# Cross-attention and feed-forward on 8 cores: TensorE's graph stage in a new order with fewer fills, and three pieces of work moved between ScalarE and VectorE

**Profiler page.** The page is one execution under the profiler, slowest core; times in us unless marked ns, Lnnn a source line. Parts: engine busy times, 40 slices in busy tenths (PEclk is TensorE's granted clock), DMA queues, the critical chain, the costliest instruction groups (busy, mean ns, idle before and its releaser), DMA issues.

```text
span 59.7 us, 838 instructions; the slowest of 8 cores (57.7 to 59.7 us)
## 1 busy us (share of the span) xinstructions
PE 51.2 (86%) x242; PEld 24.7 (41%) x242; DVE 42.4 (71%) x89; ACT 41.6 (70%) x71; POOL 22.2 (37%) x46
## 2 busy tenths in 40 slices
PE   0999999985999999995999899599996999999400
PEld 0334457445464434323543443244541674444000
DVE  3236279508769938969889998999999989905400
ACT  1805928193299449799999998999998999900000
POOL 4540000778200005889246299000089993000000
PEclk9999999999999999999999999999999999999996
DMA  0689998999989999999999997100000000000431
GB/s 0 157 253 179 269 279 246 284 347 342 343 290 362 354 298 351 330 339 349 330 340 354 338 324 260 74 21 0 0 0 0 0 16 0 5 5 11 169 144 55
DMA packets 4332, 11.66 MB, mean 195 GB/s; under 512 B 481, under 2 KB 481, under 8 KB 4322
## 3 DMA queue, kind: packets, MB, share of 16 engines
q1 hardware_dynamic: 4176, 11.28, 59.4%
q10 hardware_dynamic: 146, 0.26, 1.2%
HBM read 11.02 MB, written 0.52 MB: 193 GB/s over the span
## 4 chain that ended last, share of the span: by engine, by line
PE 29%; ACT 25%; DVE 19%; DMA 15%; issue 3%; SPq 3%; DVEq 0%
DMA ctx<-in_ctxp 15%; PE bank_pair L776 12%; PE bank_pair L714 6%; DVE h_block_max L1133 6%; ACT w1q L901 5%; DVE w_sums L1052 4%; PE bank_pair L763 4%; ACT w2q L901 3%; PE bank_pair L708 3%; ACT hidden L875 3%; ACT w1q L906 3%; SPq L548 3%; DVE w1q L1129 3%; ACT x_squares L942 2%; ACT L856 2%
## 5 line engine op out<-in xcount | busy, mean ns | idle before, releaser
L671 PE MATMUL bank_pair<-clock_fill 128*128 128x512 bf16 x70 | 20.1, 426 | 1.4 <-DVE clock_fill L1183 1.4
L671 PEld LDWEIGHTS bank_pair<-clock_fill 128*128 128x128 bf16 x70 | 7.3, 109 | 9.3 <-issue 3.0
L1052 DVE TENSOR_REDUCE w_sums<-ff_raw 128x1 f32<-128x1024 f32 (+1 forms) x7 | 7.9, 1134 | 1.7 <-DMA ff_raw<-in_ff 1.6
L756 PE MATMUL bank_pair<-w1q,xqT 128*128 128x512 bf16 x32 | 7.2, 378 | 0.6 <-DVE w1q L1129 0.6
L714 PE MATMUL bank_pair<-w,hT 128*128 128x512 f32 x16 | 7.3, 597 | 0.0
L776 PE MATMUL bank_pair<-w2q,hqT 128*128 128x512 bf16 x32 | 7.2, 379 | 0.0
L629 POOL TENSOR_SCALAR w2q<-ff_raw,w_scale 128x1024 int16<-128x1024 f32 x3 | 3.6, 1224 | 6.3 <-DVE w_scale L1116 6.2
L901 ACT ACTIVATE w2q<-ff_raw 128x1024 bf16<-128x1024 f32 (+1 forms) x6 | 5.4, 906 | 0.0
L861 ACT ACTIVATE other_than_largest<-x_graph,top 128x512 bf16<-128x512 f32 x4 | 2.8, 720 | 3.6 <-DVE top L1029 3.6
L756 PEld LDWEIGHTS bank_pair<-w1q,xqT 128*128 128x128 bf16 x32 | 3.0, 97 | 4.6 <-issue 1.5
L1133 DVE TENSOR_REDUCE h_block_max<-hidden 128x1 f32<-128x1024 f32 x4 | 4.8, 1202 | 0.0
(11 more groups left out here) (110 smaller groups left out, 84.5 us busy)
## 6 DMA issues: line engine op xcount, KB each, us to landing
ff_raw<-in_ff SPq DMA_DIRECT2D x14, 512.0 KB, 15.5
w<-in_w SPq DMA_DIRECT2D x5, 256.0 KB, 10.6
x_graph<-in_x SPq DMA_DIRECT2D x4, 256.0 KB, 4.5
ff_raw<-in_ff SPq DMA_DIRECT2D x4, 256.0 KB, 15.7
ctx<-in_ctxp SPq DMA_DIRECT2D x1, 266.0 KB, 9.1
out<-result SPq DMA_DIRECT2D x1, 256.0 KB, 3.1
out<-result ACTq DMA_DIRECT2D x1, 256.0 KB, 2.9
b<-in_b ACTq DMA_DIRECT2D x1, 2.0 KB
```

Of the source, the lines that this page charges most:

```text
L671: nc.tensor.matmul(unused, fill[:, 0:P], fill[:], start=True, stop=True)
L756: last = nc.tensor.matmul(ps_1[t][f], xqT[:, t, kc, :], w1q[:, f, kc, :], start=(kc == 0), stop=(kc == KD - 1))
L1052: nc.vector.tensor_reduce(wsums[:, i, n:n + 1], stretch(raw, i, n), AX.X, ALU.add, apply_absolute_value=True).then_inc(summed[i], 1)
```

**Old kernel.**

| what | before |
|---|---|
| time, median of 3 runs | 61.16 us (60.92 to 63.37) |
| profiled execution | 61.01 us |
| its span, slowest core (core 7) | 59.7 us |
| spans of the other cores | 57.7 to 58.7 us |
| busy PE / DVE / ACT / POOL | 86% / 71% / 70% / 37% |
| granted TensorE clock, by core | 0.986 to 0.999 |

**Computes.**

```python
def gat_layer(x, adj, W, a_self, a_neigh, b):      # per graph; twice, 8 heads of 64
    feat = einsum('nf,hfo->hno', x, W)
    e = leaky_relu(self_term[:, :, None] + neigh_term[:, None, :], 0.2)
    e = e + -1e10 * (1.0 - adj)[None]
    return elu(softmax(e) @ feat + b)
...
def bitlinear(x, w):                               # int8 rows times ternary weights
    xs = 127 / max|x| per row;  ws = 1 / mean(|w|) over all of w
    return (round(x * xs) / xs) @ (clip(round(w * ws), -1, 1) / ws).T
...
x = x + gat(gat(ctx_512, layernorm(x)), layernorm(x))   # x 4x512x512, ctx 4x512x128
x = x + bitlinear(silu(bitlinear(layernorm(x), W1)), W2) # W1 2048x512, W2 512x2048
```

**Modification.** TensorE's list: the fills ahead of the first transposes go from 10 and 3 to 4 and 1, the second layer's bias for tile 0 comes ahead of them, two fills ahead of the last hop go; the proof's rows stand two products later; around the transposes of x and W1's total the fills go from 6, 9, 14 to 10, 4, 7 and 4. ScalarE copies its half of the hops ahead of four norms instead of behind them; it takes W1's second sum from VectorE; it rounds x's tile 1, then rounds a W1 piece, squares and copies, ahead of W2's first sum instead of behind it. W2's third sum goes from ScalarE to VectorE. VectorE's elu of tile 0 comes ahead of the proof, and the factor of x's tile 1 ahead of W1's scale.

```diff
--- before.py
+++ after.py
@@ -780,17 +780,16 @@
                 last.then_inc(f2[t], 1)
 
         pe.wait_ge(cols_set, 1)
-        keep_clock(10, bank[3])
+        keep_clock(4, bank[3])
+        bias_second(0)
+        keep_clock(1, bank[3])
         turn_other(0)
-        keep_clock(3, bank[3])
         turn_other(1)
         keep_clock(1, bank[3])
-        bias_second(0)
         hops_from(0)
         hops_from(1)
         keep_clock(1, bank[4])
         hops_from(2)
-        keep_clock(2, bank[4])
         hops_from(3)
         bias_second(1)
         turn_ctx(0)
@@ -805,20 +804,21 @@
         gat_second(0, 1)
         gat_second(0, 2)
         gat_second(0, 3)
-        proof_rows()
         gat_second(1, 0)
         gat_second(1, 1)
+        proof_rows()
         gat_second(1, 2)
         gat_second(1, 3)
-        keep_clock(6, bank[3])
+        keep_clock(10, bank[3])
         turn_x(0)
-        keep_clock(9, bank[3])
+        keep_clock(4, bank[3])
         weight_total(0)
-        keep_clock(14, bank[3])
+        keep_clock(7, bank[3])
         turn_x(1)
+        keep_clock(4, bank[3])
         hidden(0, 0)
+        hidden(0, 1)
         hidden(1, 1)
-        hidden(0, 1)
         hidden(1, 0)
         keep_clock(1, bank[3])
         hidden(0, 3)
@@ -826,7 +826,7 @@
         hidden(1, 2)
         hidden(0, 2)
         proof_read()
-        keep_clock(4, bank[1])
+        keep_clock(1, bank[1])
         weight_total(1)
         keep_clock(14, bank[1])
         turn_h(1, 0)
@@ -975,41 +975,41 @@
         row_squares(2)
         others(2)
         others(3)
+        copy_hops(1)
         norm_b0()
         norm_ctx()
         norm_a()
         norm_w0()
-        copy_hops(1)
         copy_y()
         exp_first(0)
         exp_first(1)
         exp_first(2)
         exp_first(3)
+        sum_piece(0, 1)
         norm_w1()
         exp_second(0)
         sum_piece(0, 3)
         sum_piece(0, 4)
+        exp_second(1)
         square_x(0)
-        exp_second(1)
         sum_piece(0, 5)
         sum_piece(0, 6)
         sum_piece(0, 7)
         act.wait_ge(warmed, 1)
         warm(ACT.Silu)
-        sum_piece(1, 0)
+        round_x(1)
         round_piece(0, 3)
-        round_x(1)
         square_x(1)
         copy_xT(1)
-        sum_piece(1, 2)
+        sum_piece(1, 0)
         round_piece(0, 7)
         silus(0, 0)
+        silus(1, 0)
         sum_piece(1, 4)
-        silus(1, 0)
         sum_piece(1, 5)
+        silus(1, 1)
         sum_piece(1, 7)
         sum_piece(1, 8)
-        silus(1, 1)
         silus(0, 1)
         round_piece(1, 3)
         round_h(1, 0)
@@ -1189,17 +1189,16 @@
         largest(2)
         largest(3)
         row_squares(1)
+        copy_hops(0)
         row_squares(3)
-        copy_hops(0)
         sum_piece(0, 0)
-        sum_piece(0, 1)
         elu_first(0)
         elu_first(1)
         elu_first(2)
         elu_first(3)
         sum_piece(0, 2)
+        elu_second(0)
         proof()
-        elu_second(0)
         add_attention(0)
         centre(0)
         largest_of_x(0)
@@ -1207,23 +1206,24 @@
         elu_second(1)
         add_attention(1)
         centre(1)
+        largest_of_x(1)
         sum_piece(0, 8)
-        largest_of_x(1)
+        factor_x(1)
         weight_scale(0)
         round_piece(0, 1)
         dequant_x(0)
         copy_xT(0)
-        factor_x(1)
         round_piece(0, 2)
         clip(0, 0)
         clip(0, 1)
         round_piece(0, 6)
         sum_piece(1, 1)
+        sum_piece(1, 2)
         absmax_of_norm(1)
         dequant_x(1)
         clip(0, 3)
+        clip(0, 2)
         sum_piece(1, 3)
-        clip(0, 2)
         hidden_max(0, 0)
         sum_piece(1, 6)
         hidden_max(1, 0)
```

**Forecast.** On core 7 it saw three successive limits: ctx's landing and ScalarE's norms, TensorE's fills before W1's total, then nearly full VectorE. The middle's 1.1 us gain, handed through, takes 61.0 to 59.9 us, range 59.2 to 60.8.

**After the run.** The kernel now needs 3.7% more time.

The kernel after takes 63.47 us in the median of 4 runs (63.01 to 64.06), the kernel before 62.27 us in the median of its 4 runs beside it (60.92 to 63.62). The ratio is 1.037, with a 95% interval of 1.024 to 1.050: slower by 3.7%, about 2.3 us. Forecast was 59.9 us.

What follows compares the result with a forecast made beforehand.

Steps and rivals of the forecast that it cites:

- The graph stage gains 1.4 us: Front, core 7: with ScalarE's copy ahead of the norms, both ctx halves run from 11.65 to about 13.8, some 1.4 us earlier.
- The verdict, GpSimd's rounding and x's transposes stay where they are: After the graph stage: proof's rows two products later cost 1.8 us, offsetting the earlier start; transposes stay near 27.49 us.
- Five fills fewer bring W1's total 1.1 us forward: TensorE behind x's first transposes: four fills instead of nine move W1's scale from 29.98 to about 28.9 us.
- VectorE's added sum is absorbed, its terms come to about zero: VectorE behind W1's scale: one more sum adds 1.13 us; the lost factor of x and some gaps remove about 1.1 us.
- The way to no gain: Late last W1 pieces keep the scale at 29.98; the added 1.2 us sum is only half absorbed, giving 61.6 us.
- The fills as a rival: Rival explanation from the follow-up experiments: the fewer fills on TensorE, through its clock, cause the loss; no chance given.

**Why the prediction was wrong.**

The main cause of the 3.7% loss is three moves in the fixed lists of the engines that put work on the way to the two weight scales. The proof's rows stand two products later on TensorE; VectorE takes over the third sum of W2; and ScalarE's third silu stands ahead of W2's last two sums. With all three put back and the rest of the change kept, the kernel took 59.65 us against 60.53 us of the kernel before, ratio 0.994 (0.986 to 1.002). What each costs is read from the traces, on the way from the first product with W1 of the graph layers to the last result, which took 38.05 us before and 40.91 us in the changed kernel. (The graph layers have a W1 of their own; where a scale or a total of W1 is meant, it is the feed-forward weight.) Put back singly, the proof's place shortens it by 1.61 us, the third W2 sum by 1.12 us, the silu by 0.81 us. Together they give 3.02 us, not the 3.54 us of the single ones added up, so part of what they take away is the same time.

- **The graph stage gains 1.4 us.** This step failed, and with it the next. It was read from core 7, the slowest of the profiled execution, where the operand ctx landed at 11.62 us and TensorE waited for a copy on ScalarE. On the other seven cores TensorE did not wait there, and over the cores the first product with W1 started at 16.16 instead of 16.39 us. In the five kernels run afterwards with the new graph stage it started at 15.66 to 16.07 us, in the one with the old order at 16.48; so the gain is 0.2 to 0.8 us, from one profile to another. The removed fills brought little for two reasons. Ahead of the first transposes TensorE is slow: a fill takes 0.43 us there, 0.22 us later, and two passes for the bias, moved into that time, took 2.07 us instead of 0.86 us, so the first transposes started at 5.71 instead of 5.62 us. And on six of the eight cores TensorE then waited 0.4 to 0.6 us ahead of the last hop for work on x's last tile. The landing of x's tiles is 11% of the chain of waits on the slowest core after; on the slowest core before it had no line.
- **The verdict, GpSimd's rounding and x's transposes stay where they are.** This step failed. The cost of the proof's later place, 1.8 us, was sized right (1.72 us measured), but it was set off against the 1.4 us that did not come. Between the proof and the rounding GpSimd's small steps took 0.5 us more as well, so the rounding started 2.2 us later against the first product with W1, and TensorE's wait for it grew from 0.73 to 2.06 us.
- **Five fills fewer bring W1's total 1.1 us forward.** Right in size: the transposes came 2.2 us later and the scale only 1.1 us later. The sign of the outcome turned because of the step before. The reason given beside it, that ScalarE's sums end about 1.0 us earlier, did not hold: on core 3 the last of W1's ended at 27.4 us, before at 27.3. In the changed kernel W1's total did not wait for them.
- **VectorE's added sum is absorbed, its terms come to about zero.** This step failed by more than any other: from W1's scale to the first scale of the hidden rows it took 16.34 us instead of 14.61 us, 1.73 us more. The sum itself costs 1.12 us, as forecast. The 1.1 us that were to absorb it, from the tile's factor and from gaps, were not there: on core 3 the factor took 0.26 us and the only gap 0.17 us, and the forecast itself called VectorE full almost without a gap. Another 0.83 us did go away, for a reason that the forecast did not have: a clip that took 1.51 us before took 0.68 us. In all about 1.25 us went away, so the 1.1 us came out near in size by luck. Against that stand the sum and three terms that were not counted: a rounding 0.87 us longer, the rounding ahead of it 0.26 us longer, and 0.72 us of idle time. The roundings and the idle time are two waits between engines.
- The first wait is between VectorE and GpSimd. Both round pieces of W1. Before, VectorE's rounding of piece 6 was over 0.4 us before GpSimd's next began. In the changed kernel it started 0.1 us behind it and took 1.61 us instead of 0.74 us. With that rounding moved behind the two sums, and nothing else changed, it took 0.74 us again and the way was 0.86 us shorter. The trace of the kernel before already held such a meeting, in the clip: it began 0.15 us behind a rounding of GpSimd and took 1.51 us, where the other clips of W1 took 0.68 us. The Trainium skill, SBUF — State Buffer, "SBUF: two separate sides", says of the port pair that the two engines share that it is "an **exclusive lock**, not a bandwidth split": of a GpSimd instruction and a VectorE instruction that uses the pair, the one that starts first holds it to its end. With that the trace agrees: the rounding stretched by 0.87 us, close to the 1.0 us that were left of a GpSimd instruction of 1.1 us, while the reductions beside the same GpSimd work kept their 1.2 us. That the port pair is what holds the rounding up is argued from this, and no run tests it apart from the timing. Shown is that the same rounding took 1.61 us where it began 0.1 us behind GpSimd's, and 0.74 us where it began ahead of it or after it.
- The second wait is between ScalarE and VectorE. The silu of the third block now stands ahead of W2's last two sums. It needs products of TensorE, which need a clip that VectorE does behind the added sum. So a late clip delays W2's total, and VectorE stood idle 0.72 us ahead of W2's scale. With the two sums alone put back ahead of this silu the idle time was gone. The forecast costed the moves on VectorE and never followed the order of ScalarE's list past the first W2 sum.
- **The way to no gain** named late W1 loads at an unchanged scale and the added sum, 61.6 us. It had the sum, but the loads were not it: the scale was late through the proof.
- The fills as a rival are ruled out: with the change's fewer fills kept and the three moves undone the loss is gone. TensorE's clock is a by-product. In the changed kernel's profile it fell on one core of eight, the slowest, where the granted clock was 0.50 from 30 to 32 us and the way to W1's scale took 14.03 instead of 13.56 us. On six of the seven cores without a fall the loss is the same 2.85 us. On the seventh it is 2.30 us: there the scale came 0.3 us later still, VectorE's rounding began ahead of GpSimd's and took 0.74 us.

What stays open: how much each of the remaining moves gives. The kernel with the three undone is 0.9 us faster than before in the medians, but the interval of its ratio reaches 1.002, and those moves were not run singly. Its traces say where the time lies: it reaches the first product with W1 0.6 us earlier, loses 0.37 us up to W1's scale, and gains 0.52 us behind it, where the clip of 1.51 us takes 0.74 us.

**What to carry to other kernels.**

When work moves in an engine's fixed list, follow what is waiting behind it on the other engines up to the next shared point, here the two weight totals. A proof that only moved back by 1.7 us cost 2.1 us in the kernel before, and a silu that kept its length cost 0.8 us by its place. Read a gain on several cores: the slowest core of one execution may be slowest for a reason of its own, as core 7 was with its late load. Where two engines do the same kind of elementwise work, look at who starts first, for a shift of half a microsecond took a rounding from 0.74 to 1.61 us here. Such a meeting shows ahead of the change too, as one instruction that takes longer than its likes: here a clip of 1.51 us among clips of 0.68 us.

**What the runs showed of the hardware.**

- VectorE's rounding of 128x1024 from f32 to int16 takes 0.74 us alone and took 1.61 us when GpSimd's had begun 0.1 us before it. GpSimd's pair took 2.20 us without and 2.69 us with VectorE's rounding beside it. A sum of the same size on VectorE takes 1.2 us in either case. A clip of 128x2048 from int16 to bf16 takes 0.68 us, and took 1.51 us when it began 0.15 us behind a GpSimd rounding.
- TensorE's granted clock can fall after a wait of about 2 us, and does not always. Of the 32 cores in the four profiles with a wait of 2.1 us for x's tile 0 (2.3 to 3.1 us on three of them; the changed kernel, and it with the third sum put back, with the sums ahead of the silu, and with the rounding behind the sums), seven had a mean granted clock under 0.975; none of the 24 cores with a wait of 0.7 to 0.8 us had; with 3.28 us five of eight had. On core 6 of the kernel after, in stretches of 2 us (us, then busy us and instructions of PE, PEld, DVE, ACT and POOL, the granted clock, DMA share, GB/s):

```profile
26.00:28.00 2.00, 0.41 (x2) 0.00 (x0) 1.82 (x5) 2.00 (x5) 1.71 (x4) 1.00 1.02 344
...
30.00:32.00 2.00, 2.00 (x8) 0.88 (x7) 1.54 (x6) 1.46 (x3) 1.00 (x1) 0.50 1.02 348
```

The fall raises the slowest core of eight, so it counts for more in the metric than in the median core. On this core the four fills between the wait and W1's total took 1.39 instead of 1.03 us, and the seven behind the total 2.87 instead of 1.67 us.
